# The tail as three stages over groups, with turned normed rows kept by the dense stage

## What was changed

The dense stage also stores both parts of every turned tile to a new DRAM table, 512 KB a tile, on ScalarE's queue. The tail loads them for a group in four transfers, in place of norming x, turning it and splitting it. The normed rows that the residual needs come from x with one scale and one shift per row, computed once for all rows. The rounds now run three stages: queries and normalizers of group r (`a`), division, output product, sum and second norm of group r - 1 (`b`), router and experts of group r - 2 (`c`). The order of the work of each engine within a round, the order of the banks, and the buffer of the sum (now two) follow from it.

```diff
+    xtt = nc.dram_tensor("x_norm_t_parts", (NPAD, 2 * D), f32)
...
-        def high(i, p):
+        def high(i, it, p):
+            e.wait_ge(x_out[p], it * 16 + 16)
             e.wait_ge(S["x_turned"], i + 2)
             e.wait_ge(S["v_done"], i + 1)
             e.activation(xt[:, p, 0, :], pst[:, :], ACT.Copy).then_inc(S["hi_ready"], 1)
+        def keep_turned(i, p):
+            e.wait_ge(S["lo_ready"], i + 2)
+            e.dma_start(dram["xtt"].ap()[bass.ds(i * P, P), :], xt[:, p, :, :].bitcast(f32).rearrange("p a n -> p (a n)")).then_inc(x_out[p], 16)
...
             e.dma_start(dram["h1t"].ap()[bass.ds(i * P, P), :], ho[:, p, :]).then_inc(h_out[p], 16)
+            if ahead:
+                keep_turned(i + 1, 1 - p)
...
+        c.mark(e.tensor_tensor(T["xs"][:, :], K["stat"][:, :, 0], K["stat"][:, :, 2], ALU.mult))
+        c.mark(e.tensor_tensor(T["xc"][:, :], K["stat"][:, :, 1], K["stat"][:, :, 2], ALU.mult))
+        c.sync()
+        c.mark(e.tensor_scalar(T["xs"][:, :], T["xs"][:, :], 1.0, None, ALU.add))
...
-    xb, yb, xn, t1, z, xn3, ob = (sb(n, [P, GT, D]) for n in (
-        "g_x", "g_y", "g_xn", "g_sum", "g_z", "g_zn", "g_out"))
+    xb, yb, xn3, ob = (sb(n, [P, GT, D]) for n in ("g_x_sum", "g_y", "g_zn", "g_out"))
+    z = sb("g_z", [P, 2, GT, D])
     xt, qp, zt = (sb(n, [P, 2, KD, GN], f32r) for n in ("g_xn_t", "g_q_parts", "g_zn_t"))
...
-    USES = ([("q", j) for j in range(4)] + [("h", j) for j in range(2)] + [("n", j) for j in range(4)]
-            + [("g", j) for j in range(2)] + MIXED)
...
+    USES = ([("n", j) for j in range(4)] + [("q", j) for j in range(4)] + [("h", 0), ("h", 1), ("o", 0), ("o", 1), ("g", 0), ("g", 1),
+            ("o", 2), ("o", 3)] + [("w", j) for j in range(4)])
...
+    STAGE = dict(q=0, n=1, o=1, h=2, g=2, w=2)
...
-        body(0, True, False, True)
-        with e.Fori(1, NG - 1) as t:
-            body(e.snap(t), True, True, True)
-        body(NG - 1, True, True, False)
-        body(NG, False, True, False)
+        body(0, 0, (True, False, False))
+        body(1, 1, (True, True, False))
+        with e.Fori(0, NG // 2 - 1) as t:
+            h = e.snap(t)
+            for p in range(2):
+                body(e.snap(h * 2 + 2 + p), p, (True, True, True))
+        body(NG, 0, (False, True, True))
+        body(NG + 1, 1, (False, False, True))
...
+        def load_turned(g, last):
+            for j in range(GT):
+                row = (NT - 1) * P if last and j >= REST else g * GN + j * P
+                e.dma_start(xt[:, :, :, j * P:(j + 1) * P].bitcast(f32), turned[bass.ds(row, P), :].rearrange("p (a k n) -> p a k n", a=2, k=KD))\
+                 .then_inc(t_in, 16)
+        def load(r):
+            last = isinstance(r, int) and r == FULL
+            if not last:
+                e.wait_ge(S["q_done"], r * KD + 2 * KD)
+                load_turned(r + 1, isinstance(r, int) and r + 1 == FULL)
+            e.wait_ge(S["sum_ready"], r * GT + 2 * GT)
+            e.dma_start(yb[:, 0:REST if last else GT, :], tiles(y, r, 0, REST if last else GT)).then_inc(y_in, 16)
+            e.wait_ge(S["z_ready"], r * GT + 2 * GT)
+            e.dma_start(xb[:, 0:HALF, :], tiles(x, r, 0, HALF)).then_inc(x_in, 16)
+            if last:
                 e.dma_start(xb[0:LAST, HALF, :], x[(NT - 1) * P:N, :]).then_inc(x_in2, 16)
-                e.dma_start(yb[:, 0:REST, :], tiles(y, g, 0, REST)).then_inc(y_in, 16)
             else:
-                e.dma_start(xb[:, HALF:GT, :], tiles(x, g, HALF, GT)).then_inc(x_in2, 16)
-                e.dma_start(yb[:, :, :], tiles(y, g, 0, GT)).then_inc(y_in, 16)
-        load(0)
-        with e.Fori(1, FULL) as t:
+                e.dma_start(xb[:, HALF:GT, :], tiles(x, r, HALF, GT)).then_inc(x_in2, 16)
+        load_turned(0, False)
+        with e.Fori(0, FULL - 1) as t:
             load(e.snap(t))
+        load(FULL - 1)
...
-        def body(r, a, b, ahead):
+        def body(r, p, on):
+            a, b, c = on
+            u, g = r - 1, r - 2
+            if b:
+                for j in range(KD):
+                    e.wait_ge(S["qp_hi"], u * KD + j + 1)
+                    e.tensor_tensor(qp[:, 1, j, :], qf[:, j, :], qp[:, 0, j, :].bitcast(f32), ALU.subtract).then_inc(S["qp_lo"], 1)
+                wait_apart(e, y_in, u * 16 + 16, apart)
+                for j in range(GT):
+                    wait_apart(e, S["sum_a"], u * GT + j + 1, apart)
+                    e.tensor_tensor(xb[:, j, :], xb[:, j, :], yb[:, j, :], ALU.add).then_inc(S["sum_b"], 1)
+                    e.wait_ge(S["sum_b"], u * GT + j + 1)
+                    e.tensor_tensor(xb[:, j, :], xb[:, j, :], T["bias"][:, :], ALU.add).then_inc(S["sum_ready"], 1)
+            if c:
+                for j in range(2):
+                    e.wait_ge(S["hs_hi"], g * 2 + j + 1)
+                    e.tensor_tensor(hs[:, 1, j, :], hg[:, j, :], hs[:, 0, j, :].bitcast(f32), ALU.subtract).then_inc(S["hs_lo"], 1)
...
+        def rows(u, js):
+            wait_apart(e, x_in, u * 16 + 16, S["act_apart_t"])
+            wait_apart(e, x_in2, u * 16 + 16, S["act_apart_t"])
+            for j in js:
+                e.activation(xb[:, j, :], xb[:, j, :], ACT.Identity, bias=T["xc"][:, bass.ds(u * GT + j, 1)],
+                             scale=T["xs"][:, bass.ds(u * GT + j, 1)]).then_inc(S["sum_a"], 1)
+        def body(r, p, on):
+            a, b, c = on
+            u, g = r - 1, r - 2
+            for js in ((0, 1), (2, 3)):
                 if b:
-                    for j in zs:
-                        turn_hi(g, j, "z_turned", "zt_hi", zt)
+                    for j in js:
+                        query_hi(u, j)
+                if c:
+                    for j in js:
+                        turn_hi(g, j)
+            if a:
+                query(r, 0)
             if b:
+                rows(u, (0, 1))
+            if a:
+                query(r, 1)
+            if c:
                 e.wait_ge(S["rt_done"], g + 1)
                 e.wait_ge(S["hs_lo"], g * 2 + 2)
                 e.activation(lt, pss[0:2 * NE, :], ACT.Copy).then_inc(S["lt_ready"], 1)
+            if b:
+                rows(u, (2, 3))
...
-            if a:
-                for j in range(GT):
-                    n = r * KD + j
-                    if j == 0:
-                        e.wait_ge(y_in, (r + 1) * 16)
-                        e.wait_ge(S["xn_ready"], r * GT + GT)
-                        e.wait_ge(S["z_ready"], r * GT + GT)
-                    e.scalar_tensor_tensor(t1[:, j, :], xn[:, j, :], s[:, bass.ds(r * GT + j, 1), 2], xb[:, j, :], ALU.mult, ALU.add)\
-                     .then_inc(S["sum_a"], 1)
...
+        def body(r, p, on):
+            a, b, c = on
+            u, g = r - 1, r - 2
+            at = (lambda n: n) if isinstance(r, int) else e.snap
+            ca.base, cb.base, cr.base = at((r - 1) * STEPS_A), at((r - 2) * STEPS_B + 2), at(r * STEPS_R)
+            ca.n = cb.n = cr.n = 0
+            for js in ((0, 1), (2, 3)):
+                if b:
+                    for j in js:
+                        divide(u, j)
+                if c:
+                    for j in js:
+                        turn_lo(g, j)
+            if a:
+                for j in (0, 1):
+                    feature(r, j)
+            if c:
+                choose(g)
+            if a:
+                for j in (2, 3):
+                    feature(r, j)
+            if c:
+                gates(g)
+            if a:
+                norms_taken(r)
+            if c:
+                e.wait_ge(S["gt_done"], g + 1)
+                e.tensor_copy(gs[:, :], pss[0:GROWS, 0:GN]).then_inc(S["gs_ready"], 1)
+            if b:
+                summed(u, 1 - p, 0)
+            if c:
+                for j in range(2):
+                    e.wait_ge(S["g_done"], g * 2 + j + 1)
+                    e.wait_ge(S["h_taken"], g * 2 + j + 1 + 6)
+                    e.tensor_tensor(hg[:, j, :], hg[:, j, :], bank("g", j)[:, :], ALU.mult).then_inc(S["hg_ready"], 1)
+            if b:
+                summed(u, 1 - p, 1)
+            if a:
+                norms_inverted(r)
+            if b:
+                for j in (2, 3):
+                    summed(u, 1 - p, j)
+                e.tensor_scalar(va[:, :], mv[:, :, 1], LN_EPS, None, ALU.add).then_inc(S["var_ready"], 1)
+                e.wait_ge(S["sd_ready"], u + 1)
+                ca.link(e.reciprocal(r3[:, :], sd[:, :]))
+                e.scalar_tensor_tensor(n3[:, :], mv[:, :, 0], -1.0, r3[:, :], ALU.mult, ALU.mult).then_inc(S["zs_ready"], 1)
+            if a:
+                norms_parts(r)
+            if c:
+                for j in range(GT):
+                    result(g, p, j)
...
-        def turn_x(g, tiles):
-            for j in tiles:
-                e.wait_ge(S["xn_ready"], g * GT + j + 1)
-                if j < 2 and isinstance(g, int) and g == 1:
-                    e.wait_ge(S["xt_lo"], GT + j + 3)
```

(211 more changed lines are left out.)

218 lines of the change are left out of this document (43 added, 175 removed).

## The computation

```python
xn = _layernorm(x)
x = x + gnn(xn, edge_index, ...) + mix(xn[None], ...)[0]        # residual of mix is xn
x = x + ffn(_layernorm(x)[None], ...)[0]
# mix: q, k, v = xn_affine @ qkv_w.T + qkv_b, heads of 64; q, k = elu + 1
#      out = (q @ (k^T v)) / (q . sum(k) + 1e-8); out @ out_w.T + out_b + residual
# ffn: top 2 of 8 experts by softmax(xf @ Wr + br); pos = running count of the tokens of an expert,
#      kept while pos < 3125; gelu(xf @ W1 + b1) @ W2 + b2, weighted by the normed gates
```

## Where the time went without the edit

| | before |
|---|---|
| time, median of 3 runs | 4308.16 us (4305.23 to 4308.72) |
| profiled execution, its time and its span | 4305.1 us, 4303.5 us |
| TensorE busy, whole span | 3868.7 us (90%) |
| dense stage, 600 to 1225 us: TensorE, granted clock, DMA share | 565.56 of 625 us, 0.95, 0.17 |
| tail, 3240 to 4240 us: TensorE / VectorE / ScalarE / GpSimd | 914.6 / 692.7 / 441.7 / 420.9 of 1000 us |
| the same stretch: granted clock, DMA share, GB/s | 0.97, 0.16, 58 |
| a round of the tail: first query product starts at | 3737.94 and 3789.64 us, so 51.7 us |
| stores of results, 18 of 19 from 3326.5 to 4256.4 us | 51.7 us apart |
| a load of y for a group (1,024 KB), of half a group of x (512 KB) | 8.0 us, 3.6 us to landing |

### One profiled run, no edit

The page is one execution under the profiler, slowest core; times in us unless marked ns, Lnnn a source line. Parts: engine busy times, 40 slices in busy tenths (PEclk is TensorE's granted clock), DMA queues, the critical chain, the costliest instruction groups (busy, mean ns, idle before and its releaser), DMA issues. The chain is left out here.

```text
span 4303.5 us, 78235 instructions
## 1 busy us (share of the span) xinstructions
PE 3868.7 (90%) x21380; PEld 3247.2 (75%) x21380; DVE 2568.0 (60%) x7553; ACT 2056.8 (48%) x5135; POOL 1207.3 (28%) x1524
## 2 busy tenths in 40 slices
PE   2799999999849999999999688989868999999997
PEld 1699999999749999999999466666646666666665
DVE  9544444444465555555555577777766677777664
ACT  0455555555424444444444466666644444444442
POOL 0333310000032222222222333333324444444442
PEclk9999999999969999999999799999989999999998
DMA  1112111111212222222222222222231111111110
GB/s 60 43 62 64 62 64 62 64 62 64 92 48 84 86 86 87 84 85 89 83 85 83 93 96 95 95 96 100 96 100 51 58 58 71 66 58 58 58 51 25
DMA packets 129768, 314.69 MB, mean 73 GB/s; under 512 B 30250, under 2 KB 30378, under 8 KB 129738
## 3 DMA queue, kind: packets, MB, share of 16 engines
q1 hardware_dynamic: 94106, 229.71, 15.4%
q0 software_dynamic: 21824, 41.50, 3.4%
q10 hardware_dynamic: 13808, 43.13, 2.5%
HBM read 211.29 MB, written 126.24 MB: 78 GB/s over the span
## 5 line engine op out<-in xcount | busy, mean ns | idle before, releaser
L1202 PE MATMUL ps_h<-w_next,features_t_parts 128*128 128x346 f32 (+2 forms) x7680 | 1516.8, 346 | 74.0 <-DVE features_t_parts L1083 74.0
L1202 PEld LDWEIGHTS ps_h<-w_next,features_t_parts 128*128 128x128 f32 x7680 | 1245.5, 189 | 199.5 <-issue 94.4
L1011 ACT ACTIVATE features_t<-ps_t,bias_c 128x128 f32<-128x128 f32 x1296 | 369.5, 368 | 336.5 <-PE ps_t L1196 329.7
L955 POOL TENSOR_TENSOR features_t_parts<-features_t,features_t_parts 128x512 fp32r<-128x512 f32 x160 | 206.3, 1289 | 1014.4 <-ACT features_t_parts L1018 1014.4
L670 PE MATMUL ps_h<-w,x_norm_t 128*128 128x346 f32 x2844 | 466.8, 322 | 1.5 <-DVE x_norm_t L598 1.5
L670 PEld LDWEIGHTS ps_h<-w,x_norm_t 128*128 128x128 f32 x2844 | 458.2, 189 | 8.7 <-issue 1.9
L997 ACT ACTIVATE weights_steep<-ps_b,exponent_shifts 128x64 f32<-128x64 f32 x656 | 214.7, 327 | 409.0 <-DVE exponents L1103 409.0
L1128 DVE SCALAR_TENSOR_TENSOR state<-state,base_scale,ps_a 128x256 f32<-128x256 f32 x648 | 267.8, 475 | 41.4 <-PE ps_a L1188 41.2
L1090 DVE TENSOR_REDUCE edge_max<-ps_b 128x4 f32<-128x256 f32 x164 | 69.1, 422 | 331.0 <-PE ps_b L1172 331.0
L1943 PE MATMUL ps_rot<-mix_out_w,g_q_parts 128*128 128x512 f32 x960 | 252.0, 418 | 3.7 <-POOL g_q_parts L1534 3.6
L670 PE MATMUL ps_k<-wkv,x_norm_t 128*128 128x512 f32 x948 | 240.3, 403 | 0.0
(11 more groups left out here) (345 smaller groups left out, 6528.9 us busy)
## 6 DMA issues: line engine op xcount, KB each, us to landing
state<-h_table SPq DMA_DIRECT2D x166, 520.0 KB, 3.5
h_table<-next_rows SPq DMA_DIRECT2D x80, 520.0 KB, 2.7
h_table<-h_rows ACTq DMA_DIRECT2D x79, 520.0 KB, 2.7
gnn_out<-next_rows SPq DMA_DIRECT2D x80, 256.0 KB, 2.0
x_rows<-in_x_dram SPq DMA_DIRECT2D x78, 256.0 KB, 2.6
g_x<-in_x_dram SPq DMA_DIRECT2D x39, 512.0 KB, 3.6
g_y<-gnn_out SPq DMA_DIRECT2D x19, 1024.0 KB, 8.0
out_dram<-g_out POOLq DMA_DIRECT2D x19, 1024.0 KB, 4.7
```

What stands on the lines that cost most here:

```text
L955: e.tensor_tensor(ft[:, p, 1, D:HC], ff[:, 1, :], ft[:, p, 0, D:HC].bitcast(f32), ALU.subtract).then_inc(S["second_ready"], 1)
L1011: last = e.activation(ff[:, j, b * P:(b + 1) * P], pst[:, b * P:(b + 1) * P], ACT.Relu, bias=bcol[:, 4 * j + b:4 * j + b + 1])
L1202: last = e.matmul(out, ft[:, p, a, k * P:(k + 1) * P], w[:, b, k, c0:c1], start=(k == 0 and n == 0), stop=(k == KH - 1 and n == 2))
```

## Timing with the edit

Change in run time: -1.8%.

The changed kernel took 4229.33 us (median of 4, 4226.96 to 4232.12) against 4308.44 us of the kernel before in the same comparison: a ratio of 0.9817, 95% interval 0.9800 to 0.9834, 79 us less. The forecast was 4219 us, within 4180 to 4260. The profiled execution has a span of 4229.8 us.

What follows compares the result with a forecast made beforehand. The prediction took TensorE to set the tail's pace, at 51.7 us a round. Removing at most 70 + 44 + 20 = 134 us and giving back 40 and 5 left 89 us net: 4219 us, between 4180 and 4260.

Steps and rivals of the forecast that it cites:

- TensorE's waits for the routing chain and the low parts fall under whole products (70 us): Tail rounds: TensorE's waits where short routing chains end, about 70 us in 20 rounds, get covered by products of about 3 us.
- The transposes of the normed rows hold TensorE for 2.2 us a round, 44 us in all, to be added to the waits: Tail rounds: removing two transpose sets, about 1.0 and 1.2 us of a round, saves TensorE 44 us in all.
- The first half of the output product takes 7.33 us, and the second 5.85, since it waits for GpSimd's low parts; about 1 us a round, 20 us: Tail output product: dividing a round earlier removes the first half's wait for GpSimd, about 1 us a round, 20 us.
- Given back: 2 us a round, 40 us, for VectorE's tight order: Tail rounds: norm products, second-norm turns, router product and copied logits closely follow their releasers, costing an estimated 40 us.
- The first load of turned rows costs 5 us once: Tail start: the first load is 2 MB, some 16 us, where one of x had been enough; about 5 us once.
- The dense stage stores 41 MB more for nothing: Dense stage: 41 MB more stores cost nothing, at DMA share about 0.2 behind TensorE at 90% or more.
- The way to the other side, loads that outlast their 28 us: Tail round heads: 512-byte-piece loads make TensorE wait some 7 us, 140 us, about 4360 us; slower by over 0.2%: chance 0.05.

## Looking back

### Why the prediction was right, and where its steps missed

The main cause of the 79 us is the order: with the routing of an older group spread between whole products of a newer one, TensorE no longer waits for the routing chain on VectorE. Before, three such waits cost 57.5 us from 3300 to 4240 us, some 18 rounds, and a fourth, for the low parts of the turned rows, 7.6 us; after, none of them is left. With the stored rows alone, in the old order, the kernel took 4293.9 us, only 18 us less. So the new order brought the other 61 us, and the stored rows alone bring less than a quarter of the gain. With sixteen transposes a round put back into the changed kernel it still took 4230.6 us, a ratio to before of 0.9819 against the change's 0.9817. The order without the stored rows was not run: the kernel with the sixteen transposes stands in for it only on TensorE, as it has not the two passes of ScalarE and VectorE over each turned tile, and VectorE is the engine that the head of a round now waits for.

- **TensorE's waits for the routing chain and the low parts fall under whole products (70 us).** Right. The list of TensorE's waits in the steady tail holds none of them.
- **The transposes of the normed rows hold TensorE for 2.2 us a round, 44 us in all, to be added to the waits.** This step failed. They were busy time, but not time on the path. In the old order the first set filled a wait: with it gone, the wait for the gate parts grew from 0.87 to 1.69 us a round. With the second gone as well, the products behind these waits ran at half the clock for 6.8 us of a round, where it had been 3.4 us in most rounds before. A round lost 0.5 us and not 2.2, the kernel 18 us and not 44. In the new order sixteen transposes more a round were free: in 800 us of the tail the waits became 8 us shorter, and the granted clock rose from 0.97 to 1.00, which paid for most of the rest.
- **The first half of the output product takes 7.33 us, and the second 5.85, since it waits for GpSimd's low parts; about 1 us a round, 20 us.** The size was about right, and both halves now take about 5.8 us, but the cause was read wrongly: that the size came out is luck. In the round with the 7.33 us the profile has no wait for GpSimd; the granted clock was at half. The first two lines are slices of 2 us of that round in the kernel before (length, busy and count, granted clock, DMA share, GB/s):

```profile
3718.00:3720.00 2.00, 2.00 (x8) 0.53 0.00 0
3720.00:3722.00 2.00, 2.00 (x7) 0.61 0.00 0
...
3668.69 0.97 PE L1943 MATMUL ps_rot<-mix_out_w,g_q_parts 128*128 128x512 f32 x3 [0.38 <-POOL g_q_parts L1534]
3669.93 3.75 PE L1943 MATMUL ps_rot<-mix_out_w,g_q_parts 128*128 128x512 f32 x15 [0.28 <-POOL g_q_parts L1534]
```

The other two are from the round before it, whose clock stayed at 1.00: there the product does wait for the low parts. Such waits are 3.0 us together in all rounds from 3300 to 4240 us. In most rounds the lost time was the clock's, behind TensorE's waits for the routing, and it left this place with those waits. It did not leave the tail: the mean granted clock is 0.97 before and after, as the half clock now comes at the head of a round.
- **Given back: 2 us a round, 40 us, for VectorE's tight order.** This step was too small. The norm products at the head of a round do wait for results still in their banks, but the turns, the router product and the logits wait for nothing in the list of TensorE's waits. The shortest rounds measured, with the reciprocal of the normalizers made a copy, are 43.9 us long with TensorE never at rest, and the changed kernel's take about 46.8 and 48.9 us in turn. That is 2.9 us in every round and 1.0 us more in the mean, 3.9 us.
- **The 2.9 us** are VectorE's late sums. The 3.35 us reciprocal stands between the second and third of them, so the results are taken about 3 us late. As a copy of it (the queries are then not divided) the rounds without a jump fell to 43.9 us.
- **The 1.0 us** are the jump back of the loop, which the prediction had not seen. Behind it VectorE stands for 2.7 us, and TensorE's next twelve products run at 4.61 us in place of 3.05. With six rounds a trip in place of two the kernel took 4213.9 us, some 20 us less.
- **The first load of turned rows costs 5 us once.** The first query product came 1.2 us later than before. The first results were 11.1 us late; one more round of filling is in that, in which the norm products waited 5.69 us for the normalizers, where the kernel before had one such wait of 5.51 us and the changed one two.
- **The dense stage stores 41 MB more for nothing.** Right: TensorE was busy for 566.35 of 625 us there, 565.56 before.
- **The way to the other side, loads that outlast their 28 us.** It did not happen: no wait for a load is listed in the steady tail, at a DMA share of 0.31, with 6.1 us as the median of a 512 KB load.

The forecast was 89 us less and 79 us came, and the nearness is in part luck. Per round the sum took 134 / 20 = 6.7 us away and gave 2 back, which makes a round of 47.0 us. At TensorE's own pace a round is 43.9 us, so 7.8 us had gone, and 3.9 us were given back, which makes 47.8 us. The two misses, 1.1 us too little taken away and 1.9 us too little given back, have opposite signs; the 0.8 us that they leave are 16 us in 20 rounds, nearly all that lies between the forecast's 89 us and the 73.7 us between the two profiled executions. In the 6.7 us the transposes stand at their full time, which is right only for a round at TensorE's own pace; in the changed kernel, whose rounds wait for VectorE, they are worth nothing that can be measured.

The jump took back what other work would have gained, and that is shown: with the reciprocal made a copy alone, the kernel gained about 5 us, within the noise, since the stall of VectorE at the jump grew from 2.7 to 6.7 us. With six rounds a trip as well it took 4181.3 us, 35 us less than with six rounds a trip alone. With the copy, and the 1 MB result store held back until VectorE's first division behind the jump, it took 4211.3 us, 18 us less than with the copy alone.

### What to carry to other kernels

Work that is taken off the busiest engine is worth its busy time only where that engine does not go on to wait for the same chain: read which wait stands behind it before adding the two. Before a long product is put down to a wait, look at the granted clock of that stretch and at whether the timeline shows the wait at all. In a software pipeline, count the engine that feeds the head of the round as well; TensorE's waits had moved from the middle of the round to its head, where VectorE's longest operation arrived late. Look at every second round by itself when a trip of the loop holds two.

### What the runs showed of the hardware

- A loop of one round per trip had no packet of the instruction queues from 3340 to 4140 us; with two rounds a trip there were 41 in the changed kernel, and VectorE stood for 2.5 to 3.1 us at each jump. With six rounds a trip there were 71, and only the rounds behind the two jumps were longer: the packets away from a jump cost nothing that shows. The Trainium skill, "Runtime: NRT & Kernel Launch", section "Instruction fetch mechanics", says that a taken branch whose target is outside the window held at hand forces a fetch by DMA before execution goes on; the rows agree, with packets at 3668 and 3671 us around a jump at which VectorE stood from 3670.6 to 3673.3 us.
- Transfers of the kernel can lengthen that stall. In the kernel whose reciprocal is a copy, with a 1 MB store in front, it was 6.69 us, and with the store held back 4.74 us.
- After a stretch in which TensorE mostly waited, the granted clock fell to 0.50, the 1.2 GHz level, when the products had already begun again (in the changed kernel at 3674.9 us, behind products that began at 3674.03, for 3.4 us): twelve of them took 4.61 us and not 3.05 after 2.05 us of waiting behind thin work, and 3.07 us where extra transposes had filled part of that stretch and 1.03 us of waiting was left. Filling the stretch with work that nobody needs cost nothing (4230.6 against 4229.3 us).
